# First expert layer: choosing one expert per token by two maxima and falling numbers

## The diff under test

The router of the first expert layer has its own path for the choice. Before, every pair of experts of a token was compared (greater, and equal with a lower index), the results added and counted, and the expert that no other beats taken. Now the largest share of each token is found, all shares are compared with it for equality, the hits multiplied by the numbers 8, 7, ..., 1, and the largest product's place is the choice. The numbers come as one more small constant, `f0_falling`, with the others of `f0`. The two buffers of pairs are no longer allocated for this router; the other three routers are as they were.

```diff
--- before.py
+++ after.py
@@ -221,8 +221,9 @@
 
 
 
-    def __init__(self, k, L, E, kind, mem, lower=None, top=1, bank=0, own=None):
+    def __init__(self, k, L, E, kind, mem, lower=None, top=1, bank=0, own=None, falling=None):
         self.own = own or k.T
+        self.falling = falling
         self.k, self.L, self.E, self.kind, self.lower, self.top, self.bank = k, L, E, kind, lower, top, bank
         self.scores_ready = k.count("scores_ready")
         self.exps_ready = k.count("exps_ready")
@@ -230,8 +231,11 @@
         self.load_summed = k.count("load_summed")
         self.load_used = k.count("load_used")
         self.st = k.buffer(mem, "route_stat", [P, k.T])
-        self.beats = k.buffer(mem, "route_beats", [P, self.own, E, E])
-        self.ties = k.buffer(mem, "route_ties", [P, self.own, E, E])
+        if kind == "argmax":
+            self.beats = self.ties = None
+        else:
+            self.beats = k.buffer(mem, "route_beats", [P, self.own, E, E])
+            self.ties = k.buffer(mem, "route_ties", [P, self.own, E, E])
         self.sel = k.buffer(mem, "route_selected", [P, self.own, E])
         self.load_e = k.buffer(mem, "route_load", [P, E])
         self.passes = 2 if kind == "softmax_top" else 1
@@ -243,6 +247,7 @@
         per_token = [P, own, E]
         pair = [P, own, E, E]
         link = lambda ins: k.dve(dve, ins)
+        falling = self.falling
         k.dve.start()
 
         def row(W):
@@ -265,6 +270,13 @@
 
 
         L = L[:, 0:own, :]
+        if kind == "argmax":
+            link(dve.tensor_reduce(st[:, :], L, AX.X, ALU.max))
+            link(dve.tensor_tensor(sel[:, :, :], L, row(L), ALU.is_equal))
+            link(dve.tensor_tensor(sel[:, :, :], sel[:, :, :], falling[:, :].unsqueeze(1).broadcast_to(per_token), ALU.mult))
+            link(dve.tensor_reduce(st[:, :], sel[:, :, :], AX.X, ALU.max))
+            link(dve.tensor_tensor(L, sel[:, :, :], row(L), ALU.is_equal))
+            return k.dve.end()
         link(dve.tensor_tensor(beats[:, :, :, :], L.unsqueeze(2).broadcast_to(pair),
                                L.unsqueeze(3).broadcast_to(pair), ALU.is_gt))
         link(dve.tensor_tensor(ties[:, :, :, :], L.unsqueeze(2).broadcast_to(pair),
@@ -273,9 +285,6 @@
         link(dve.tensor_tensor(ties[:, :, :, :], ties[:, :, :, :], tri, ALU.mult))
         link(dve.tensor_tensor(beats[:, :, :, :], beats[:, :, :, :], ties[:, :, :, :], ALU.add))
         link(dve.tensor_reduce(sel[:, :, :], beats[:, :, :, :], AX.X, ALU.add))
-        if kind == "argmax":
-            link(dve.tensor_scalar(L, sel[:, :, :], float(top), None, ALU.is_lt))
-            return k.dve.end()
         link(dve.tensor_scalar(sel[:, :, :], sel[:, :, :], float(top), None, ALU.is_lt))
         if kind == "balanced":
             dve.wait_ge(self.load_summed.sem, self.load_summed.after(1))
@@ -445,7 +454,7 @@
 
     nc = k.nc
     w = k.w["f0"]
-    chooser = Router(k, W[:, :, :], FE, "argmax", mem, w["lower"], 1)
+    chooser = Router(k, W[:, :, :], FE, "argmax", mem, falling=w["falling"])
     k.weights(mem, "f0b", ("w2",))
     with nc.Block() as block:
         @block.sync
@@ -3042,7 +3051,7 @@
     with ExitStack() as ctx:
         k = Core(nc, ctx, dram)
         k.all_primed = [k.count(n, c) for n, c in PRIMED.items()]
-        k.weights(ctx, "f0", ("router", "lower", "before", "floors", "slot_no"))
+        k.weights(ctx, "f0", ("router", "lower", "before", "floors", "slot_no", "falling"))
         k.weights(ctx, "a1", ("w", "wo", "rope"))
 
         k.token_row, k.taken = ctx.enter_context(nc.sbuf_tensor("token_row", [P, T], I32)), k.keep("taken_rows", [P, 4, D])
@@ -3137,6 +3146,7 @@
     w2 = expert_rows(i["L0_ffn_w2"]).reshape(P, FE, FF // P * D)
     a["f0b_w2"] = np.concatenate([w2, rows(i["L0_ffn_b2"])], 2)
     a["f0_floors"] = rows(np.arange(T, dtype=np.float32) * P)
+    a["f0_falling"] = rows(FE - np.arange(FE, dtype=np.float32))
     a["f0_slot_no"] = rows(np.arange(SLOTS, dtype=np.float32))
     a["f0_before"] = np.triu(np.ones((P, P), np.float32), 1)
     a["f2_router"] = by_chunk(i["L2_ffn_router_w"].T)
```

## What the kernel has to compute

```python
def _L0_ffn_ref(x, gate_w, gate_b, w1, b1, w2, b2):
    xt = x.reshape(-1, x.shape[-1])                  # 2048 x 192
    gates = jax.nn.softmax(xt @ gate_w + gate_b, axis=-1)
    expert_idx = jnp.argmax(gates, axis=-1)
    out = jnp.zeros_like(xt)
    for e in range(8):
        h = jax.nn.gelu(xt @ w1[e] + b1[e], approximate=False)   # 192 -> 768
        y = h @ w2[e] + b2[e]
        out = jnp.where((expert_idx == e)[:, None], y, out)
    return out.reshape(orig_shape)

h = h + _L0_ffn_ref(_layernorm(h, axis=-1), ...)
```

## Where the time went without the edit

| | |
|---|---|
| time, median of 3 runs | 1172.49 us (1171.98 to 1173.54) |
| profiled execution | 1170.98 us |
| span of its slowest core, core 7 | 1169.1 us |
| spans of the 8 cores | 1159.3 to 1169.1 us |
| busy share PE, DVE, ACT, POOL | 75%, 62%, 35%, 23% |
| busy PE, DVE, POOL from 212 to 258 us, of 46 us | 1.83, 17.46, 16.31 us |
| busy PE from 258 to 300 us, of 42 us | 41.62 us |

### Profiler output for the unedited kernel

How to read it: one execution, slowest core, us unless ns; L and a number is a source line. 1 busy time by engine, 2 the same in 40 slices (tenths; PEclk the granted TensorE clock), 3 DMA queues, 4 the chain that set the end, 5 groups by cost and what they waited for, 6 DMA issues and landing times. The chain is left out here.

```text
span 1169.1 us, 25125 instructions; the slowest of 8 cores (1159.3 to 1169.1 us)
## 1 busy us (share of the span) xinstructions
PE 879.1 (75%) x10060; PEld 741.4 (63%) x10060; DVE 724.9 (62%) x1988; ACT 414.1 (35%) x940; POOL 274.6 (23%) x304
## 2 busy tenths in 40 slices
PE   5478968219997477977887899986785878964538
PEld 2346758219997355765664799975654868944527
DVE  3657875603333499984997489866737862127763
ACT  2346872102221234342221554423238843221012
POOL 1243442140001864431001044421301520000000
PEclk9688999559999798988995999978789986985559
DMA  8250000530001390000000000000000025000000
GB/s 221 79 193 29 4 3 32 191 122 26 21 22 45 82 282 8 2 2 1 1 1 1 1 2 2 1 1 1 1 1 0 2 95 175 1 2 3 5 1 7
DMA packets 23827, 48.69 MB, mean 42 GB/s; under 512 B 7662, under 2 KB 18976, under 8 KB 22912
## 3 DMA queue, kind: packets, MB, share of 16 engines
q1 hardware_dynamic: 22176, 43.94, 12.0%
q0 software_dynamic: 1536, 3.15, 0.9%
HBM read 40.00 MB, written 7.08 MB: 40 GB/s over the span
## 5 line engine op out<-in xcount | busy, mean ns | idle before, releaser
L592 PE MATMUL psum<-f_xt_slot,f_slot_w 128*128 128x128 f32 x552 | 67.3, 280 | 0.0
L592 PEld LDWEIGHTS psum<-f_xt_slot,f_slot_w 128*128 128x128 f32 x552 | 65.3, 197 | 0.5 <-ACT f_xt_slot L623 0.5
L658 DVE TENSOR_TENSOR f_y<-psum,f0b_w 128x192 f32<-128x192 f32 x23 | 8.2, 358 | 68.0 <-PE psum L604 68.0
L604 PE MATMUL psum<-f_slot_w,f_hidden 128*128 128x192 f32 x276 | 48.5, 326 | 0.0
L1124 POOL DMA_INDIRECT taken_rows<-routed_y,token_row x16 | 16.1, 1004 | 126.8 <-POOLq L552 124.1
L604 PEld LDWEIGHTS psum<-f_slot_w,f_hidden 128*128 128x128 f32 x276 | 44.4, 190 | 0.0
L838 DVE BATCH_NORM_STATS2 bn_stats<-residual 128x6 f32<-128x192 f32 x100 | 35.9, 359 | 11.9 <-POOL residual L1130 8.8
L346 PE MATMUL psum<-f_xt,f_w 128*128 128x256 f32 x168 | 42.5, 403 | 0.5 <-PEq L1028 0.5
L2858 PE MATMUL psum<-a_w,a_weighed_t 128*128 128x192 f32 x160 | 32.1, 353 | 13.9 <-ACT a_weighed_t L2910 13.9
L645 DVE COPY f_slot_w<-f0a_w 128x1536 f32 x23 | 21.8, 954 | 29.8 <-PE psum L592 29.1
L1370 PE MATMUL psum<-f_xt,f_wqk 128*128 128x128 f32 (+1 forms) x256 | 37.3, 297 | 4.0 <-DVE f_probs_blocks L1488 4.0
(11 more groups left out here) (514 smaller groups left out, 2535.6 us busy)
## 6 DMA issues: line engine op xcount, KB each, us to landing
f0a_w<-in_f0a_w SPq DMA_DIRECT2D x1, 6144.0 KB, 20.9
f0b_w<-in_f0b_w SPq DMA_DIRECT2D x1, 5376.0 KB, 18.3
f_w<-in_f_w SPq DMA_DIRECT2D x1, 4096.0 KB
tok_x<-in_tok_x SPq DMA_DIRECT2D x4, 896.0 KB, 14.4
f2late_w<-in_f2late_w SPq DMA_DIRECT2D x1, 3072.0 KB, 13.1
routed_x<-tok_zeros SPq DMA_DIRECT2D x1, 2208.0 KB, 19.4
routed_y<-f_y SPq DMA_DIRECT2D x23, 96.0 KB, 1.7
f_x_sorted<-routed_x SPq DMA_DIRECT2D x2, 768.0 KB, 9.0
```

What stands on the lines that cost most here:

```text
L592: last = pe.matmul(ps[:, 2 + 2 * (s % 2) + f // HALF, f % HALF * P:(f % HALF + 1) * P], w1s[:, s % RING, c, f * P:(f + 1) * P], XT[:, s % ...
L604: last = pe.matmul(ps[:, 6 + s % 2, 0:D], hid[:, s % 2, f * P:(f + 1) * P], w2s[:, s % RING, f, :], start=(f == 0), stop=(f == NF - 1))
```

## Measured

Run time stayed within half a per cent, down by 0.46%.

Over 22 runs of each kernel the median went from 1173.05 us to 1168.03 us. The ratio of the changed kernel to the one before is 0.9954, with a 95% interval of 0.9942 to 0.9966, so the change is faster by 0.46%, or about 5.4 us of 1173; the medians differ by 5.0 us. The prediction was 1167.8 us in a range of 1166.0 to 1169.8 us.

The account below looks back on a forecast made before the run. The prediction took one serial chain from last router score to first expert matmul to bound the kernel there. The sum was 1172.5 - 4.9 + 0.3 = 1167.9 us; it predicted 1167.8 us, range 1166.0 to 1169.8 us.

Parts of the forecast that it names:

- one serial chain: From last router score to first expert matmul, each step waits for the one before; nothing else shown there ends later.
- the removed part: In the router's choice on VectorE: five steps over 1,024 elements and a 0.23 us comparison, 6.52 us to its end.
- the added steps: In the router's choice on VectorE: five steps over 128 elements, near 0.32 us each with wait, about 1.6 us.
- the balance: In the router's choice: removed steps less added steps, 4.9 us saved, all on the chain.
- the base: Whole kernel before the change: 1172.5 us, from which the forecast subtracts.
- the fall: Whole kernel: the drop in time, 4.9 us saved in the choice less 0.3 us allowed for overlap.
- The allowance for overlap: At the scatters: the load of `f0b_w` still runs when they now start and could delay them; 0.3 us allowed.
- The way to no gain: Load and earlier scatters share DMA engines; sorted rows still arrive at 258.35 us, kernel stays 1172.5 us (within 0.2%: 0.08).
- the rest only shifts: After the experts: work unchanged, so it should only shift, though clock or waits can give or take a microsecond.

## Review

### Why the prediction was right

**Main cause.** The time fell because five small VectorE steps took the place of five large ones and a small one in a chain that all later work of this stage waits for. The mean way from the router's reciprocal to the first prefix matmul went from 7.67 to 2.74 us, 4.93 us less. The medians fell by 5.0 us (1173.05 to 1168.03 us), the ratio of 0.9954 says 5.4 us, and its interval 4.0 to 6.8 us. With the large steps put back three times in the chain, fifteen steps in all, the kernel took 1185.67 us; with the same fifteen steps issued where VectorE otherwise waits it took 1169.11 us, though VectorE was then busy for 14.9 us longer than before the change, and as long as with the steps in the chain (739.8 and 739.1 us).

**What bounds the kernel there.** The prediction took the stage as one serial chain: choice, prefix sums, ranks, sixteen scatters, load of the sorted rows, first transpose. That held. After the change each of these links still begins when the one before ends, and each but the first keeps its length within 0.4 us.

**The sum.** The prediction priced the removed part at 6.52 us, the added steps at 0.32 us each or 1.6 us together, and the balance at 4.9 us. The trace gives 0.29 us for each new step and 0.32 or 0.33 us from start to start. The 0.32 us had been read from two steps that took 0.61 us together, both called steps over 128 elements, but the second is a reciprocal over 16. The error is small, about 0.02 us over five steps. The agreement of the total, 1167.8 us predicted and 1168.03 us measured, is in part luck: the base was taken 0.6 us too low, from three runs, and the fall as 4.6 us where 5.0 to 5.4 us were measured. The Trainium skill, in "VectorE: DVE Perf Modes", section "The TRN2 errata — SBUF-src ops pay a fixed extra latency per instruction", gives (N+151)/0.96 ns for the fp32 `tensor_tensor` add. An estimate from that formula is 1,224 ns at 1,024 elements and 291 ns at 128. The trace agrees, also for the comparisons, the multiplication and the reductions: the steps took 1.22 and 0.29 us, so an eighth of the elements costs a quarter of the time.

**The allowance for overlap.** The prediction allowed 0.3 us because the load of the second expert weights would now run beside the first scatters. The size fits, 0.19 us more from first to last scatter, but the reason was not the right one. Another 0.35 us came with the load of the sorted rows, a time that differs by core and execution whatever the kernel. With 3,392 KB more loaded behind those weights the scatters kept exactly that pace, 19.81 us, and the kernel took 1167.06 us. That load ran beside thirteen of the sixteen scatters, and those away from VectorE's copies still lasted 0.96 us each. What the trace shows is that a scatter's issue lasts 0.96 us by itself and longer, 1.1 to 1.4 us, while VectorE copies expert weights. Before the change the four copies ran in one piece beside the first three scatters. Now VectorE waits 1.9 to 4.4 us for the load between the second and the third copy, and the pair that follows meets one or two scatters further on, on some cores for a longer stretch. That the copies are what stretches these issues is read from where the long ones lie; it wasn't tried by itself, and they aren't all of it. With the fifteen large steps issued behind the copies, a scatter that began after the last copy took 1.50 to 1.54 us on four cores, and why is open. The Trainium skill says in "SBUF — State Buffer", section "SBUF: two separate sides", in its note on the "DVE blocks DMA" trap, that a GpSimd-issued DMA waits for its descriptors while VectorE runs an fp32 copy within SBUF. The trace agrees in kind, with 0.1 to 0.45 us more per scatter beside a copy.

**What was missed without cost.** VectorE's new wait for the second expert weights, 4.36 us on core 7, was not named. It lies off the path: the copies are done some 18 us before the first transpose.

**The way to no gain.** The prediction named as the strongest one that load and scatters share the DMA engines so badly that the sorted rows arrive no earlier. Sharing is there: with the added 3,392 KB the median scatter took 6.4 us to land in place of 2.3 us. It doesn't reach the end, since the last scatters come after the load.

**Behind the stage.** The prediction assumed that the rest only shifts, with a microsecond either way. The mean from the first transpose to the end was 910.48 us before and 910.61 us after, in one execution each. That fits, but such means lay between 909.1 and 912.9 us in the other kernels, so it isn't known to 0.1 us.

### What to carry to other kernels

Look for the stage in which one engine works through dependent small steps while the others stand idle, and price each step from rows of the same size. There a microsecond removed was about a microsecond gained, while fifteen steps of 1.22 us in an engine's idle stretch cost nothing that could be measured. Ask of such a step how much of it is width. Going from 1,024 to 128 elements took three quarters of a step's time, not seven eighths, and of the 4.93 us gained the narrower steps gave about 4.65 us and the step that went about 0.25 us. From the two durations a step's fixed part is 0.16 us, an estimate: little of 1.22 us, but over half of 0.29 us. So at 1,024 elements cut the width first, and at 128 the number of steps. Before fearing that an earlier start collides with a load, ask whether the transfer that ends last in the chain is among those that collide.

### What the runs showed of the hardware beyond what was expected

The issue of a scatter and its landing are decoupled. Beside a load that kept the DMA engines of core 7 busy for 94% of the time, landings went from 2.3 to 6.4 us at the median while the issues went on every 1.23 us away from VectorE's copies.

The first load of sorted rows, 192 KB, took from 2.4 to 5.3 us, and not by kernel. In the changed kernel it was 2.6, 2.6, 2.6 and 2.5 us on cores 0, 2, 4 and 6 and 4.9, 4.5, 5.2 and 4.6 us on cores 1, 3, 5 and 7. Before the change it was 5.3, 3.7 and 4.7 us on cores 1, 3 and 7, and 2.5 to 2.7 us on the others, core 5 among them. That is the 0.35 us by which the mean way from this load to the first transpose differs between before and after. With the large steps put back in the chain a slow one fell on an even core (5.1 us on core 6). The Trainium skill says in "HBM Reference", section "Specifications (TRN2)", that NeuronCores share a memory domain in pairs. Whether that is the cause stays open: each core's times count from its own start, and no run here separates the cores.
